# Value matmuls ahead of projections, a down projection in two parts, and output projections in halves: a two-layer program on one core

## The chip, the cores and the metric

One Trainium2 chip (trn2), one of its cores. The metric is the time of one execution in device microseconds. Engines are named PE (TensorE; PEld is its weight load), DVE (VectorE), ACT (ScalarE), POOL (GpSimd) and SP (SyncE).

## What is computed

Input x is 8 batches x 512 tokens x 128, float32. Two layers, each `x = x + s * silu(f)` with xn = layernorm(x):

- First layer: s is attention over 16 heads of size 8 (layernorm, qkv projection, q and k divided by their norms, softmax over 512 keys, output projection, residual); f is a mixture of 8 experts with a capacity, top-1, 128 to 512 to 128.
- Second layer: s is a recurrent attention, 16 heads of 64, in segments of 64 tokens. A segment has softmax attention within itself and reads a memory matrix that the earlier segments of its batch have built; a sigmoid gate mixes both, and an output projection follows. f is a gated FFN (128 to 352 to 128) whose activations and weights are rounded blockwise to a 4-bit float grid.

```python
att_dot = softmax(q @ k.T * scale) @ v
att_mem = (sq @ mem) / (sq @ z)          # sq = elu(q) + 1
mem = mem + sk.T @ v                     # sk = elu(k) + 1
y = (gate * att_mem + (1 - gate) * att_dot) @ Wout.T
```

## The kernel before, in words

All x stays in SBUF. An early part normalises, routes tokens, runs the experts and turns weights. Then come two parts.

**First layer, in stages.** `stage(nxt, attn, prev, prev2)` is one block of four engine programs, closed by a barrier of all engines. It works on up to four batches at once: projects qkv of batch nxt, runs softmax attention of the batch in hand, finishes the first layer of prev and runs the second layer's FFN of prev2. There are 11 stages: nxt alone; attention with nxt (two stages, starting at 282.86 and 334.77); a loop `Fori` with all four roles, five times (386.03 to 676.48); attention, prev and prev2 without nxt (676.48); and two without attention. Stages are told apart in the trace by turn_qk (line 789).

Attention has 32 steps m, eight for each group of four heads. The order on PE is written out: in step m `scores(m + 2)` (line 806, waits for exp(m)), then whatever a table puts there (gate_up, turns, qkv, down), then `values(m)` in odd steps (line 820, waits for exp(m)). ACT does exp(m) (line 966) in each step, then, at steps 8, 16 and 24, copies bank 4, the finished output of a group, to o_sb (line 970, waits for the values of the step before), then other work of the tables. PSUM banks 0 to 3 hold scores, 4 the output, 5 turned outputs; 6 and 7 are shared by qkv, gate_up, turned hidden values, the down projection, xn1 and xq. Other work by step: gate_up tiles 0 to 3 at 2, 4, 6, 8 on PE (line 833), their tanh on ACT two steps later (line 983); turned outputs of attention at 12; qkv tiles at 15, 17, 18, 19 (line 902); turned hidden values at 17, 20, 21 (line 931) and their copies two steps later; down projection, 24 matmuls, at 23 (line 938), its tanh at 24 (line 1005); xn1 turned at 25 (line 918), copied at 27 (line 990); high parts of q and k on ACT at 25 and 26 (line 998); xq turned at 31 (line 948).

DVE's queue is one fixed order: copies of qk, gated tiles (lines 1058, 1061) with division and rounding to the 4-bit grid (lines 141 to 163), s0, `keep_qkv` (lines 1050, 1052) between the steps of x1, a Newton iteration for 1/norm, xn1, division of xq, `finish_ffn` (line 1076), `low_part(0)` (line 1083, waits for high part 0), rounding of xq, `low_part(1)`, norm_o. POOL scales q and k (line 1033), which ACT's high part waits for.

**Second layer, in segments.** 64 segments m, 8 a batch, n = m % 8; two segments are a tile pair. While a batch is attended, the projections of the next (fills K, Q and V in banks 1, 0, 1, three a segment, lines 1334 and 1327) are made, so the last batch (m = 56 to 63) has none. PE per segment: turn_k (1353), spread_gate of the last segment (1372), turn_probs (1388), fill, memory_rows of the last segment (1381), new_memory (1399), fill, scores(m + 1) (1347), values(m) (1409), fill, turn_att(m - 1) (1424), and in odd segments `out_rows_of` (1432, 16 instructions in the trace), the output projection of a tile pair in bank 7. `scores(m + 1)` at n = 7 waits for ACT's copies of all Q and K fills (line 1491). `spread_gate` writes banks 6 and 7, so it waits for y_scaled, DVE's reading of bank 7:

```python
if m >= 3:
    pe.wait_ge(a.y_scaled, (m + 1) // 2 - 1)
```

DVE per segment: `scale_rows` (1654) in even ones, scaled_memory (1607), sk (1675), `finish_rows` (1658), memory_values (1613, 1617), add_segment (1636, 1640, 1646), less_maximum of the next segment (1585, 1589), softmax_values (1594, 1598), keep_v (1578), positive_q (1662). ACT copies turned attention in four pieces (`place_att`, 1500). POOL adds att_mem (1553) and spreads the gate (1547). SP stores v, loads it back and stores the output.

## Time and profile before

| what | us |
|---|---|
| median of 3 runs | 1392.96 |
| lowest, highest | 1390.50, 1395.71 |
| profiled execution, its own time | 1391.78 |
| its span in the trace | 1390.1 |
| mean granted PE clock | 0.942 |
| PE busy | 1136.6 (82%) |
| PEld busy | 686.3 (49%) |
| DVE busy | 860.2 (62%) |
| ACT busy | 804.7 (58%) |
| POOL busy | 224.4 (16%) |

The span runs from the first to the last instruction of one execution; 1.7 us of the execution's own time lie around it. Times in rows are from the span's start. "Clock" is the granted TensorE clock, 1.00 for 2.4 GHz and 0.50 for 1.2 GHz, as the mean of a stretch. A timeline row has start, duration, engine, line, operation, output and inputs, and in brackets how long the engine was idle ahead of it and who ended that.

### The profile page before, as it was taken

The page shows a single profiled execution, that of the slowest core. Times are in us where ns is not written, and L with a number is a line of the kernel's source. Part 1 is how long each engine was busy: PE and PEld are TensorE (multiplying, and loading weights), DVE is VectorE, ACT ScalarE, POOL GpSimd, SP SyncE. Part 2 cuts the span into 40 slices and gives each one's busy share as a digit, 9 for nine tenths or more (in the row PEclk, how much of TensorE's full clock was granted, in tenths as well). Part 3 has the DMA queues.
Part 4 walks back from the last instruction along what each step waited for, and adds up shares of the span by engine and source line. Part 5 has one row for each costly group of instructions (what it writes and reads, how often), then busy time and mean ns, then how long its engine had stood idle before and what let it go on. Part 6 is the DMA issues. An engine that isn't in the chain of part 4 may idle for free. (4 is left out here: it accounts for less than half of the span.)

```text
span 1390.1 us, 35676 instructions
## 1 busy us (share of the span) xinstructions
PE 1136.6 (82%) x14369; PEld 686.3 (49%) x14369; DVE 860.2 (62%) x2181; ACT 804.7 (58%) x1337; POOL 224.4 (16%) x238
## 2 busy tenths in 40 slices
PE   6539979377788979889786489999999999999976
PEld 5325767122233333333334246666666666666665
DVE  6771131324577868677667526777777777777785
ACT  1203334077777777777771126666666666666674
POOL 3006200102111120111101001212121212121221
PEclk9999999688999999999995599999999999999998
DMA  9301301000000000000000023232323232222220
GB/s 271 85 0 40 82 20 36 13 1 13 3 15 8 7 14 0 14 8 7 15 1 15 0 57 84 66 71 64 70 64 71 64 70 64 68 67 69 65 52 8
DMA packets 179553, 60.46 MB, mean 43 GB/s; under 512 B 145256, under 2 KB 176338, under 8 KB 179408
## 3 DMA queue, kind: packets, MB, share of 16 engines
q1 hardware_dynamic: 177360, 54.71, 15.9%
q0 software_dynamic: 2048, 3.71, 1.0%
q8 instruction: 104, 1.70, 0.5%
q14 instruction: 41, 0.34, 0.1%
HBM read 33.30 MB, written 25.56 MB: 42 GB/s over the span
## 5 line engine op out<-in xcount | busy, mean ns | idle before, releaser
L966 ACT ACTIVATE probs<-ps 128x1024 f32<-128x1024 f32 x256 | 252.7, 1030 | 21.5 <-PE ps L806 20.9
L820 PE MATMUL ps<-probs,v_aug 128*32 128x512 f32 x1024 | 145.8, 643 | 1.3 <-ACT probs L966 0.8
L1553 POOL TENSOR_TENSOR att<-att,att_mem 128x512 f32<-128x512 f32 x56 | 71.5, 1276 | 390.0 <-DVE att_mem L1617 390.0
L806 PE MATMUL ps<-qk_t 32*128 32x512 f16 x512 | 97.3, 401 | 44.3 <-ACT probs L966 41.5
L806 PEld LDWEIGHTS ps<-qk_t 32*128 32x128 f16 x512 | 23.3, 91 | 181.5 <-ACT probs L966 109.0
L500 ACT ACTIVATE x<-ps,b_t 128x512 f32<-128x512 f32 (+2 forms) x88 | 50.3, 585 | 100.4 <-PE ps L446 99.2
L1500 ACT ACTIVATE att_t<-ps 64x256 f32<-64x256 f32 x256 | 95.9, 375 | 12.2 <-PE ps L1424 7.5
L1505 ACT ACTIVATE prob<-prob 128x512 f32<-128x512 f32 x64 | 40.4, 631 | 80.2 <-DVE prob L1589 80.2
L1517 ACT ACTIVATE sk<-ps 128x512 f32<-128x512 f32 x64 | 38.2, 597 | 72.7 <-PE ps L1353 72.1
L1334 PE MATMUL ps<-xn_t_all,wq_t 128*64 128x256 f32 x512 | 70.6, 397 | 8.7 <-ACT att_t L1500 3.6
L1585 DVE TENSOR_REDUCE smax<-ps 128x8 f32<-128x512 f32 x64 | 44.2, 690 | 49.9 <-PE ps L1347 49.9
L833 PE MATMUL ps<-wgu_t,xq_t 128*128 128x352 f32 x128 | 55.1, 560 | 23.1 <-DVE ffn_h L1061 21.1
L1334 PE MATMUL ps<-xn_t_all,wk_t 128*64 128x256 f32 x512 | 70.3, 396 | 4.4 <-PEq L1231 3.6
L1327 PE MATMUL ps<-wv_t,xn_t_all 128*128 128x512 f32 x128 | 72.0, 645 | 0.0
L456 PEld LDWEIGHTS ps<-w,x 128*128 128x128 f32 x536 | 63.1, 192 | 5.6 <-issue 3.3
L1432 PE MATMUL ps<-wo_t,att_t 128*128 128x128 f32 x512 | 64.2, 280 | 1.7 <-ACT att_t L1500 1.7
L456 PE MATMUL ps<-w,x 128*128 128x128 f32 x536 | 63.2, 275 | 0.0
L1432 PEld LDWEIGHTS ps<-wo_t,att_t 128*128 128x128 f32 x512 | 61.3, 196 | 2.1 <-ACT att_t L1500 2.1
L1578 DVE TENSOR_TENSOR v_stage<-ps,one_less_gate 128x512 f32<-128x512 f32 x64 | 43.6, 681 | 22.4 <-PE ps L1327 19.8
L1607 DVE TENSOR_TENSOR mem_g<-ps,mem 128x512 f32<-128x512 f32 x56 | 38.5, 688 | 26.8 <-PE ps L1372 26.8
L1347 PE MATMUL ps<-k_t,q_t 64*64 64x64 f32 x2048 | 45.4, 225 | 10.8 <-ACT q_t L1491 9.1
L1347 PEld LDWEIGHTS ps<-k_t,q_t 64*64 64x64 f32 x2048 | 36.8, 135 | 34.1 <-issue 34.0
(272 smaller groups left out, 2406.5 us busy)
## 6 DMA issues: line engine op xcount, KB each, us to landing
vd<-v_stage SPq DMA_DIRECT2D x256, 64.0 KB, 2.0
v_rows<-vd SPq DMA_DIRECT2D x256, 64.0 KB, 2.5
xs<-zeros SPq DMA_DIRECT2D x1, 2240.0 KB, 10.5
rows<-xs SPq DMA_DIRECT2D x7, 320.0 KB, 5.0
ys<-rows SPq DMA_DIRECT2D x7, 320.0 KB, 2.5
x<-in_L_attn_x SPq DMA_DIRECT2D x8, 256.0 KB, 4.6
x_b<-in_L_attn_x SPq DMA_DIRECT2D x8, 256.0 KB, 2.9
out<-x_all SPq DMA_DIRECT2D x32, 64.0 KB, 2.1
```

Of the source, the lines that this page charges most:

```text
L456: mm = pe.matmul(bank[4 + c % 2][:, i * P:(i + 1) * P], hid[:, (FB * c + f) % (2 * FB), i * P:(i + 1) * P], w2[:, e, f, :], start=(f == 0) ...
L500: act.activation(hid[:, u % (2 * FB), 0:cols.shape[1]], bank[u % FB][:, 0:cols.shape[1]], ACT.Relu, bias=b1_t[:, e * FB + f:e * FB + f + 1 ...
L806: mm = pe.matmul(bank[2 * (m % 2) + k], qk_t[rows_j, g, 1, kb * P:(kb + 1) * P], qk_t[rows_j, g, 0, :], start=True, stop=True)
L820: mm = pe.matmul(bank[4][32 * j:32 * j + 32, :], v_aug[:, kb, g * HG + j, :], probs0[:, (m - 1 + j // 2) % 4, j % 2 * TOK:(j % 2 + 1) * TO ...
L833: mm = pe.matmul(bank[6 + k][:, 0:INTER], xq_t[:, i * P:(i + 1) * P], wgu_t[:, k, :], start=True, stop=True)
L966: act.activation(probs0[:, m % 4, :], ps[:, 2 * (m % 2):2 * (m % 2) + 2, :].rearrange("p a n -> p (a n)"), ACT.Exp, scale=SCALE0).then_inc ...
L1327: pe.matmul(fill_bank(b, p), xn1_t_all[:, b * TOK + f // 2 * P:b * TOK + (f // 2 + 1) * P], wv_t[:, f % 2 * 512:(f % 2 + 1) * 512], start= ...
L1334: mm = pe.matmul(fill_bank(b, p)[HALVES[h], k * 256:(k + 1) * 256], (wq_t, wk_t)[what][:, c * DK:(c + 1) * DK], halves, start=True, stop=True)
L1347: mm = pe.matmul(bank[2 + g][HALVES[h ^ g], j * DK:(j + 1) * DK], q_t[HALVES[h], b % 2, n, 2 * j + g, :], k_t[HALVES[h], b % 2, n, 2 * j + ...
L1432: mm = pe.matmul(bank[7][:, 0:P], att_t[:, i % 2, c].rearrange("p m g u -> p (m g u)"), wo_t[:, c, :], start=(c == 0), stop=(c == CH // 2 ...
L1500: act.activation(att_t[HALVES[h], m // 2 % 2, :, m % 2, g:HEADS1:2, :].rearrange("p c m u -> p m c u"), turned[HALVES[g], :, h], ACT.Copy) ...
L1553: g.tensor_tensor(att[:, m % 2], att[:, m % 2], att_mem[:], ALU.add).then_inc(a.att_done, 1)
```

## The change

In the first layer: `values(15)` and `values(23)` are issued right after the step's scores, ahead of a qkv tile and of the down projection; the tanh of gate tile 2 is moved on ACT from step 8 to 7; the down projection is two parts at steps 23 and 24, its tanh at 26; xn1 is turned at 27 and copied at 28; the high parts are at 27 and 29. In the second layer: at n = 7 with fills, values(m) go ahead of scores(m + 1); in the last batch the output projection of a tile pair is made in two halves, each ahead of a segment's values, in bank 1 (the last one in bank 2), its reading by DVE moves behind softmax_values, and spread_gate waits for y_scaled no more. No arithmetic is added or left out.

```diff
@@ -747,6 +747,8 @@
         GATE_UP_AT = (2, 4, 6, 8)
+        GATE_TANH_AT = (4, 6, 7, 10)
+        VALUES_FIRST = (15, 23)
         SQUARES_AT = 21
...
@@ -868,6 +870,8 @@
                             scores(pe, m + 2)
+                        if attn and m in VALUES_FIRST:
+                            values(pe, m)
                         if m == 0 and prev is not None:
...
@@ -909,7 +913,7 @@
                             gate_up(pe, GATE_UP_AT.index(m))
-                        if m == 25 and prev is not None:
+                        if m == 27 and prev is not None:
                             pe.wait_ge(s.s0_done, 1)
...
@@ -931,9 +935,9 @@
                                 mm.then_inc(s.hq_turned, 1)
-                        if m == 23 and prev2 is not None:
+                        if m in (23, 24) and prev2 is not None:
                             pe.wait_ge(s.hq_t_done, 3)
-                            for i in range(TT):
+                            for i in range(2 * (m - 23), 2 * (m - 23) + 2):
                                 for k, (i0, w) in enumerate(IB):
...
@@ -947,7 +951,7 @@
                             mm.then_inc(s.xq_turned, 1)
-                        if attn and m % 2 == 1:
+                        if attn and m % 2 == 1 and m not in VALUES_FIRST:
                             values(pe, m)
...
@@ -977,20 +981,20 @@
                             act.activation(tanh0[:], moe[:], ACT.Tanh, scale=0.5).then_inc(s.tanh_done, 1)
-                        if m - 2 in GATE_UP_AT and prev2 is not None:
-                            i = GATE_UP_AT.index(m - 2)
+                        if m in GATE_TANH_AT and prev2 is not None:
+                            i = GATE_TANH_AT.index(m)
                             act.wait_ge(s.gu_done, i + 1)
...
                             act.activation(flat_n, flat_qk, ACT.Square).then_inc(s.squared, 1)
-                        if m == 27 and prev is not None:
+                        if m == 28 and prev is not None:
                             act.wait_ge(s.xn1_turned, 1)
                             act.activation(xn1_t_all[:, bass.ds(prev * TOK, TOK)], bank[7], ACT.Copy).then_inc(s.xn1_t_done, 1)
-                        if 25 <= m < 27 and nxt is not None:
-
-                            a = m - 25
+                        if m in (27, 29) and nxt is not None:
+
+                            a = (m - 27) // 2
                             act.wait_ge(s.scaled, 1)
...
@@ -1000,8 +1004,8 @@
                                 act.activation(hq_t[0:w, k, :], bank[HQ_BANK[k]][0:w, :], ACT.Copy).then_inc(s.hq_t_done, 1)
-                        if m == 24 and prev2 is not None:
-                            act.wait_ge(s.down_done, 1)
+                        if m == 26 and prev2 is not None:
+                            act.wait_ge(s.down_done, 2)
                             act.activation(ffn[:], bank[6], ACT.Tanh, scale=0.5).then_inc(s.dtanh_done, 1)
...
@@ -1274,6 +1278,12 @@
+        IN_BANK_7 = (SEGMENTS - NSEG) // 2 - 2
+        Y_PARTS = range(CH // 4), range(CH // 4, CH // 2)
+
+        def y_bank(i):
+            return 7 if i <= IN_BANK_7 else 1 if i < TILE_PAIRS - 1 else 2
+
         def has_memory(m):
...
@@ -1365,7 +1375,7 @@
                         pe.wait_ge(a.att_mem_done, rows_so_far(m) - 1)
-                    if m >= 3:
+                    if 3 <= m < SEGMENTS - NSEG:
                         pe.wait_ge(a.y_scaled, (m + 1) // 2 - 1)
...
@@ -1425,13 +1435,16 @@
-                def out_rows_of(i):
+                def out_rows_of(i, pieces=range(CH // 2)):
...
                     pe.wait_ge(a.att_t_done, 8 * (i + 1))
-                    for c in range(CH // 2):
-                        mm = pe.matmul(bank[7][:, 0:P], att_t[:, i % 2, c].rearrange("p m g u -> p (m g u)"), wo_t[:, c, :],
+                    if i > IN_BANK_7:
+                        pe.wait_ge(a.y_scaled, i)
+                    for c in pieces:
+                        mm = pe.matmul(bank[y_bank(i)][:, 0:P], att_t[:, i % 2, c].rearrange("p m g u -> p (m g u)"), wo_t[:, c, :],
                                        start=(c == 0), stop=(c == CH // 2 - 1))
-                    mm.then_inc(a.y_done, 1)
+                    if pieces[-1] == CH // 2 - 1:
+                        mm.then_inc(a.y_done, 1)
...
@@ -1462,18 +1475,23 @@
                         fill(b + 1, A_SEGMENT * n + 1)
-                    if m + 1 < SEGMENTS:
+                    if m + 1 < SEGMENTS and not (filling and n == NSEG - 1):
                         scores(m + 1)
+                    if m >= SEGMENTS - NSEG + 1:
+                        out_rows_of((m - 3) // 2, Y_PARTS[(m - 3) % 2])
                     values(m)
+                    if filling and n == NSEG - 1:
+                        scores(m + 1)
                     if filling:
...
                         turn_att(m - 1)
-                    if m >= 3 and m % 2 == 1:
+                    if 3 <= m < SEGMENTS - NSEG and m % 2 == 1:
                         out_rows_of(m // 2 - 1)
...
                 spread_gate(last)
+                out_rows_of(TILE_PAIRS - 2, Y_PARTS[1])
                 memory_rows(last)
...
@@ -1651,7 +1669,7 @@
                         v.wait_ge(a.out_done, i)
-                    v.scalar_tensor_tensor(y_ffn[:], ffn_all[:, i, :], 0.5, bank[7][:, 0:P], ALU.mult, ALU.mult).then_inc(a.y_scaled, 1)
+                    v.scalar_tensor_tensor(y_ffn[:], ffn_all[:, i, :], 0.5, bank[y_bank(i)][:, 0:P], ALU.mult, ALU.mult).then_inc(a.y_scaled, 1)
...
@@ -1667,14 +1685,14 @@
                     b, n = m // NSEG, m % NSEG
-                    if m >= 4 and m % 2 == 0:
+                    if 4 <= m <= SEGMENTS - NSEG and m % 2 == 0:
                         scale_rows(m // 2 - 2)
...
                                            ALU.add, ALU.max).then_inc(a.sk_done, 1)
-                    if m >= 4 and m % 2 == 0:
+                    if 4 <= m <= SEGMENTS - NSEG and m % 2 == 0:
                         finish_rows(m // 2 - 2)
...
@@ -1682,12 +1700,15 @@
                     softmax_values(m)
+                    if m > SEGMENTS - NSEG and m % 2 == 0:
+                        scale_rows(m // 2 - 2)
+                        finish_rows(m // 2 - 2)
                     if b + 1 < BATCH:
...
                         positive_q(m)
+                scaled_memory(SEGMENTS - 1)
                 scale_rows(TILE_PAIRS - 2)
-                scaled_memory(SEGMENTS - 1)
                 finish_rows(TILE_PAIRS - 2)
```

## Rows read from the trace of the kernel before

**Rows 1.** stretches of four stages: us, PE busy (instructions), clock, DMA, GB/s

```profile
502.28:560.40 58.12, 49.16 (x324) 0.97 0.03 9
676.48:730.38 53.90, 45.21 (x312) 0.97 0.04 10
282.86:334.77 51.91, 40.05 (x249) 0.83 0.00 1
334.77:386.03 51.26, 40.49 (x273) 0.90 0.04 10
```

**Rows 2.** timeline, 517 to 520 us, ACT, then DVE, then PE

```profile
517.91 0.60 ACT L970 ACTIVATE o_sb<-ps 128x512 f32<-128x512 f32 x1 [1.80 <-PE ps L820]
516.88 0.89 DVE L145 TENSOR_TENSOR ffn_h<-ffn_h,qrecip 128x704 f32<-128x704 f32 x1
518.89 0.52 DVE L1058 SCALAR_TENSOR_TENSOR ffn_t<-ffn_t,ps 128x352 f32<-128x352 f32 x1 [1.12 <-ACT ffn_t L983]
520.02 1.45 PE L833 MATMUL ps<-wgu_t,xq_t 128*128 128x352 f32 x4 [1.86 <-DVE ffn_h L1061]
```

**Rows 3.** timeline, 529 to 537 us, PE, ACT, PE, DVE

```profile
529.33 0.91 PE L902 MATMUL ps<-qkv_t,h_t 128*128 128x384 f32 x2
531.31 0.60 ACT L970 ACTIVATE o_sb<-ps 128x512 f32<-128x512 f32 x1 [1.93 <-PE ps L820]
532.88 0.39 PE L806 MATMUL ps<-qk_t 32*128 32x512 f16 x2 [1.31 <-ACT probs L966]
536.74 0.42 DVE L1050 TENSOR_TENSOR qk<-ps,qkv_b 128x256 f32<-128x256 f32 x1 [1.29 <-PE ps L902]
```

**Rows 4.** timeline, 543 to 550 us, PE, ACT, PE

```profile
543.08 2.94 PE L938 MATMUL ps<-wd_t,hq_t 128*128 128x128 f32 x24
547.08 0.60 ACT L970 ACTIVATE o_sb<-ps 128x512 f32<-128x512 f32 x1 [3.15 <-PE ps L820]
549.14 0.39 PE L806 MATMUL ps<-qk_t 32*128 32x512 f16 x2 [1.80 <-ACT probs L966]
```

**Rows 5.** timeline, end of that stage and start of the next, DVE, PE

```profile
554.85 0.69 DVE L163 TENSOR_TENSOR xq<-xq,qscale_x 128x512 f32<-128x512 f32 x1
556.48 0.66 PE L948 MATMUL ps<-ident,xq 128*128 128x128 f32 x4
560.40 1.07 PE L789 MATMUL ps<-ident,parts 128*128 128x128 f16 x16 [2.10 <-PEq L1176]
```

**Rows 6.** timeline, clock low, PE; then ACT at two stage starts

```profile
550.51 1.93 PE L820 MATMUL ps<-probs,v_aug 128*32 128x512 f32 x8
339.45 5.68 ACT L966 ACTIVATE probs<-ps 128x1024 f32<-128x1024 f32 x6
389.85 3.87 ACT L966 ACTIVATE probs<-ps 128x1024 f32<-128x1024 f32 x4
```

**Rows 7.** timeline, ACT in the first attention stage

```profile
323.10 1.06 ACT L998 ACTIVATE parts<-qk_n 128x1024 f16<-128x1024 f32 x1 [2.20 <-POOL qk_n L1033]
```

**Rows 8.** timeline around a batch boundary of the second layer, PE, DVE

```profile
1315.22 0.69 PE L1347 MATMUL ps<-k_t,q_t 64*64 64x64 f32 x32 [1.30 <-ACT q_t L1491]
1319.70 0.29 DVE L1654 SCALAR_TENSOR_TENSOR y_ffn<-ffn_all,ps 128x128 f32<-128x128 f32 x1 [0.27 <-PE ps L1432]
```

**Rows 9.** stretches of two segments: us, busy of PE, PEld, DVE, ACT, POOL, clock

```profile
1332.97:1339.11 6.14, 4.75 (x151) 3.59 (x149) 4.87 (x12) 4.51 (x10) 1.85 (x2) 1.00 0.19 45
1339.11:1346.87 7.76, 6.47 (x165) 5.51 (x165) 7.07 (x15) 5.69 (x11) 1.85 (x2) 1.00 0.20 46
```

**Rows 10.** timeline, last 16 us, DVE, then PE

```profile
1375.53 0.29 DVE L1654 SCALAR_TENSOR_TENSOR y_ffn<-ffn_all,ps 128x128 f32<-128x128 f32 x1 [1.58 <-PE ps L1432]
1376.68 0.69 DVE L1607 TENSOR_TENSOR mem_g<-ps,mem 128x512 f32<-128x512 f32 x1 [0.87 <-PE ps L1372]
1380.87 1.08 PE L1424 MATMUL ps<-ident,att 128*128 128x128 f32 x4 [2.65 <-POOL att L1553]
1383.62 3.78 PE L1432 MATMUL ps<-wo_t,att_t 128*128 128x128 f32 x16 [1.67 <-ACT att_t L1500]
```

## The prediction

> **What bounds the kernel now.** I read the granted clock and the waits first, then the timeline of one stage of the first layer, engine by engine, then the second layer in stretches of one segment. In the first layer five of the eight attention stages are one loop body and last 58.1 us each, PE busy 49.2 of them at a clock of 0.97; the eighth lasts 53.9, the first two 51.9 and 51.3 [rows 1]. No engine is full. PE, ACT and DVE hand the bound to each other, and what is to be seen in a stage is where two of them stand still together. I find three such places in the third loop stage (502.28 to 560.40), and they repeat in each of the five.
>
> One: at step 8 ACT waits 1.80 us for the value matmuls ahead of the o_sb copy, and the gate tanh of tile 2 is queued behind that copy; so DVE, done with the division at 517.77, waits 1.12 for it, and PE's gate_up(3) waits 1.86 for DVE [rows 2]. Two: at step 16 ACT waits 1.93 for values(15), which PE issues behind the first qkv matmuls (0.91), and PE then waits 1.31 for exp(17); DVE is idle 1.29 for the third qkv tile [rows 3]. Three: at step 24 ACT waits 3.15 for values(23), which stand behind the whole down projection (24 matmuls, 2.94 us); PE then idles 1.80 before scores(27) [rows 4].
>
> The second layer is PE's: seven times, once at each batch boundary, PE waits 1.30 for ACT's copy of the last Q fill before it may form the next scores; DVE is later idle 0.27 before y_ffn [rows 8]. In the last batch the fills are gone and DVE sets a segment's length: 6.14 us without an output projection, 7.76 with one [rows 9]. The tail is a chain with nothing beside it [rows 10].
>
> **The change, part by part.**
>
> *Gate tanh 2 at step 7.* It leaves the queue behind o_sb. It now waits for gate_up(2), which PE issues one step before, and exp(8) starts after it, later than before, while o_sb still waits for values(7), which end about then. DVE can take tile 2 when its division ends, at 517.77 in place of 518.89 [rows 2]: all of DVE's queue, and gate_up(3) behind it, moves 1.1 earlier, I take **1.2** as PE and DVE overlap slightly. No less than 0 (exp(8) is put back at worst by what o_sb waited for anyway), no more than the 1.86.
>
> *values(15) ahead of qkv.* ACT's copy is released one qkv tile earlier, at most 0.9. But qkv tile 1 waits for DVE's keep of tile 0, and DVE is without a gap there after the first place's 1.2. So of 0.9 only some 0.1 reaches DVE's queue (its keep of tile 2 follows PE by 1.29 idle now [rows 3]); ends 0 and 0.9. DVE's queue is then **1.3** early.
>
> *values(23) ahead, down projection in halves, high parts and xn1 later.* ACT gets its copy some 3 us sooner [rows 4], the rest of the steps 24 to 31 follows, and the second half of the down projection (1.47) hides beside exp(25) and exp(26). High parts at 27 and 29 end before DVE asks for them, as it first has xn1, its division and the rest of the FFN to do. What is late next is DVE: its xq chain ends at 554.85 + 0.69 = 555.54 and PE turns xq at 556.48, 0.94 later [rows 5]. DVE has gained only 1.3, so the end of the stage gains 1.3 + 0.94, **2.3** us, not 4. Without its cover (DVE late by 1 us more) this part is worth 1.3.
>
> *The clock.* In this stage the clock falls after the idle 1.80 and the value matmuls at 550.51 take 1.93, while ACT is continuously busy, so that fall costs nothing now. The change takes that idle away and leaves PE idle about 2.1 us before it turns xq, in addition to the 2.10 at the seam of two stages [rows 5]; between them lie only four transposes and eight value matmuls, some 1.6 us (0.66 and about half of 1.93). This is emptier than the stretch ahead of today's fall. If the clock goes to its lower level (1.2 GHz) there, the transposes take 1.08 in place of 0.66 [rows 5, 10] and the value matmuls up to 1.93 in place of half of it: 1.4 us on the path that ends the stage. If it falls at the start of the next stage, I compare two starts: at the low clock ACT reaches the run of exponentials at 339.45, 4.68 after the start at 334.77; at the high one at 389.85, 3.82 after 386.03 [rows 1, 6]: 0.86. One fall costs 0.9 to 1.4, two 2.3, none 0. I take **1.6**, between one and two. Each loop stage then gains 0.7, the five 3.5; ends 0 (2.3 lost) and 11.5.
>
> The Trainium skill (TensorE: Matmul & The Clock Gate, "Why this matters for your kernels") warns that idle gaps between bursts of matmuls bring the clock back down. By its advice alone one closes gaps and gains; by that the fall ahead of 550.51 would go and, as the seam's 2.10 made no fall of its own in this stage, nothing would take its place, and the five stages would give 11.5. That the trace shows: in this stage the gap of 1.80 was followed by a fall and that of 2.10 was not, so gap length alone doesn't decide here.
>
> *The eighth stage* has the same first wait and the same 3.15, but no qkv and little on DVE. It gains the 1.2 and part of the 3.15; ends 1.2 and 4.3, I take **3.0**, near the upper end, because DVE has room. *The first attention stage* loses a wait of ACT of 2.20 for the scaled q and k [rows 7], since the high part is asked for two steps later, and has the gain of values(15) undiluted: ends 0.9 and 3.1, **2.5**. *The second* ends with DVE's xq chain: 0.85 gained by values(15), as much lost to a low clock at its end: 0, ends -0.9 and 1.4. *The two stages without attention* keep their order: 0. First layer: 3.5 + 3.0 + 2.5 = **9.0**.
>
> *Second layer, seven boundaries.* The value matmuls run in the 1.30 of idle; the scores start when they do now, so DVE's maximum isn't earlier. PE reaches turn_k some 0.6 sooner, but the gate's spread waits for y_scaled, and DVE only has 0.27 of idle to give [rows 8]. 7 x 0.27 = **1.9**; ends 0 and 4.2. keep_v and the V fill behind the later scores lose nothing, as the scores' time is ACT's.
>
> *Last batch.* A half projection goes ahead of values(m), where PE waits for DVE anyway; banks 1 and 2 carry it, so the gate's spread in bank 7 doesn't wait for y_scaled. A segment is 6.14; two are 12.28, plus y_ffn and its addition, twice 0.29 [rows 10], 12.86 against 13.90 [rows 9]. Three such pairs: **3.1**; ends: half the product (half of 16 matmuls, 3.78 / 4 = 0.95 at the upper level [rows 10]) displaces each of seven values, and 3.5 is lost; or 5. The copies of att_t that a half waits for (place_att) end just as the scores do, so nearly nothing queues there.
>
> *Tail.* Gone from DVE's chain: waits of 1.58 and 0.87 and y_ffn 0.29, 2.74; added: 0.95 ahead of the last values, and 0.5 for the previous tile's rows: **1.3**; ends 0 and 2.7. The last four transposes and 16 matmuls ran at the low clock (1.08, 3.78) [rows 10]; the idle of 2.65 ahead stays, so I leave them. Second layer: **6.3**.
>
> Sum against the profiled execution: 1391.78 - 9.0 - 6.3 = 1376.5. It lies 1.2 under the median of the three runs, well within their spread (1390.50 to 1395.71), and I forecast **1376.5**.
>
> **The rivals.** *The clock stays up at the seams.* For it: five stages pass the seam's 2.10 at full clock. Against: the new gap before xq lies close ahead. Gives 8.0 more in the loop and about 1 around it: 1367.5.
>
> *The halves and the seams eat most.* Two falls per stage (2.3, all of the loop's gain, so 3.5 back) and no gain in the last batch's pairs (3.1 back): 1376.5 + 6.6 = 1383.
>
> *Slower: the clock stays low into the stages.* One mechanism, at the seams: the first attention stage runs at 0.83 and the third loop stage at 0.97 [rows 1]. At 0.83, 0.14 of 58 us is a lost 8.1 us of PE cycles; with PE busy 85% some 6.9 on the path, less the 2.3 gained, 4.6 a stage. It decides once a stage loses over 2.3 plus the 2.4 that each of the five must yield to use up the rest of the gain (3.0 + 2.5 + 6.3 = 11.8 over five). Fully met: 5 x 4.6 - 11.8 = 11 slower, 1403. For it: the second attention stage, at 0.90, didn't recover at once either [rows 1]. Against: PE is busy nearly throughout steps 2 to 28, and a single fall recovered in each loop stage.
>
> *The change does nothing that counts*: another wait (DVE's qkv keeps, ACT's exp(8) after the tanh) takes each place, 1388 to 1392.
>
> **How the numbers follow.** Forecast 55%, clock stays up 17%, most eaten 19%, slower 4%, nothing 5%. The range for 8 in 10 goes from 1366 to 1386: it takes in the first three, but for the case of halves and seams at their worst. About 0.5% of the time, 7 us, is what a measurement can tell: faster is under 1386. Of the 19% some 4 lie above that: faster 0.87, same 0.09, slower 0.04.
>
> **What would show it.** Right: in a loop stage gate_up(3) without its 1.86, the o_sb copy of step 24 without 3.15, and stage starts 56 to 57.5 us apart; PE idle about 2 us before it turns xq, DVE without a gap from the third qkv tile on; a low clock at the seams. In the second layer still a wait of some 0.6 of the scores at the seven boundaries, segments of the last batch at 6.1 and 6.7 us, y_ffn without waits. Wrong: a stage over 58 or under 55.5 us; DVE waiting for the high part; value matmuls of the last batch that DVE waits for; a segment with half a projection over 7 us.

## The result, and the profile after

| what | before | after |
|---|---|---|
| median of 5 runs, us | 1392.96 | 1378.28 |
| lowest, highest | 1390.50, 1399.12 | 1377.07, 1387.98 |
| profiled execution, its span | 1391.78, 1390.1 | 1387.98, 1386.3 |
| mean granted PE clock | 0.942 | 0.927 |
| PE, DVE, ACT busy | 1136.6, 860.2, 804.7 | 1154.6, 860.1, 805.9 |

The ratio is 0.9903, with an interval of 0.9881 to 0.9926: 14.7 us faster than the kernel before on the same chip. The profiled execution of after is the slowest of its five runs, 9.7 over the median, so its rows tell which waits went and which came, and the medians tell what that is worth. In it DVE and ACT are busy as long as before; PE is busy 18 us longer with the same matmuls, at a lower clock. Its mean granted clock of 0.927 is the lowest of the five (the others have 0.932 to 0.935), so the usual price is smaller, but all five lie under the 0.942 of the profile of before. That is the price of this change, and most of what follows is about it.

First the stages, as the distances between the first turn_qk of one stage and of the next; the last three rows end where PE begins the next part. Each column is one profiled execution; the experiments named are explained below.

| stage, us | before | after | e1 | e3 | e4 | e6 | e10 |
|---|---|---|---|---|---|---|---|
| first attention stage | 51.9 | 48.0 | 48.8 | 51.7 | 50.4 | 48.4 | 51.1 |
| second | 51.3 | 52.5 | 51.1 | 50.7 | 51.3 | 53.6 | 51.1 |
| five of the loop | 290.5 | 295.0 | 292.3 | 290.5 | 313.2 | 282.9 | 293.5 |
| eighth | 53.9 | 54.6 | 50.2 | 51.2 | 55.2 | 49.6 | 52.2 |
| two without attention | 75.5 | 74.3 | 74.6 | 75.4 | 73.8 | 74.5 | 75.8 |
| second layer | 584.2 | 579.2 | 584.0 | 582.3 | 582.8 | 576.6 | 588.4 |

Stretches of after: two loop stages and the eighth stage, then two segments of the last batch, with the columns of [rows 1, 9]:

```profile
440.03:500.39 60.36, 53.12 (x325) 21.38 (x325) 44.65 (x107) 43.97 (x54) 9.42 (x8) 0.88 0.03 8
500.39:558.76 58.37, 51.46 (x324) 21.71 (x325) 44.35 (x107) 43.90 (x54) 9.40 (x8) 0.92 0.03 9
678.19:732.74 54.55, 49.72 (x313) 19.69 (x313) 31.62 (x70) 40.68 (x50) 5.31 (x5) 0.87 0.04 10
1330.24:1336.28 6.04, 5.72 (x159) 4.54 (x157) 5.63 (x12) 4.77 (x11) 1.85 (x2) 1.00 0.20 46
1336.28:1342.87 6.59, 5.77 (x157) 4.57 (x157) 6.11 (x15) 5.09 (x11) 1.84 (x2) 1.00 0.24 54
```

The waits are gone or shorter and these loop stages aren't: 58.37 and 60.36 against 58.12 [rows 1], at a clock of 0.92 and 0.88 in place of 0.97. Only the first of the five is shorter, 56.80 at 0.97. The timeline of after says where. PE of the third loop stage and, from 558.76 on, the start of the fourth, then ACT, then DVE:

```profile
518.27 1.45 PE L835 MATMUL ps<-wgu_t,xq_t 128*128 128x352 f32 x4 [0.43 <-DVE ffn_h L1065]
...
530.28 0.39 PE L808 MATMUL ps<-qk_t 32*128 32x512 f16 x2 [0.47 <-ACT probs L970]
...
553.77 1.03 PE L952 MATMUL ps<-ident,xq 128*128 128x128 f32 x4 [1.97 <-DVE xq L163]
554.73 1.94 PE L822 MATMUL ps<-probs,v_aug 128*32 128x512 f32 x8
558.76 1.07 PE L791 MATMUL ps<-ident,parts 128*128 128x128 f16 x16 [2.10 <-PEq L1180]
...
560.49 1.70 PE L791 MATMUL ps<-ident,parts 128*128 128x128 f16 x16
...
564.76 1.93 PE L822 MATMUL ps<-probs,v_aug 128*32 128x512 f32 x8
...
567.17 2.71 PE L835 MATMUL ps<-wgu_t,xq_t 128*128 128x352 f32 x4
...
517.37 0.60 ACT L974 ACTIVATE o_sb<-ps 128x512 f32<-128x512 f32 x1
...
528.72 0.60 ACT L974 ACTIVATE o_sb<-ps 128x512 f32<-128x512 f32 x1 [1.08 <-PE ps L822]
...
542.23 0.60 ACT L974 ACTIVATE o_sb<-ps 128x512 f32<-128x512 f32 x1
...
534.91 0.42 DVE L1054 TENSOR_TENSOR qk<-ps,qkv_b 128x256 f32<-128x256 f32 x1 [1.21 <-PE ps L906]
...
553.02 0.69 DVE L163 TENSOR_TENSOR xq<-xq,qscale_x 128x512 f32<-128x512 f32 x1
```

Against the rows of before: gate_up(3) waits 0.43 where it waited 1.86, and the o_sb copy of step 8 waits for nothing where it waited 1.80 [rows 2]; the copy of step 16 waits 1.08, not 1.93 [rows 3]; that of step 24 waits for nothing, not 3.15 [rows 4]. PE's wait at step 16 is 0.47 for 1.31, and DVE's wait for the third qkv tile 1.21 for 1.29 [rows 3]. Each is what the change was to do. The new place is the end of the stage: PE is idle 1.97 before it turns xq and 2.10 at the seam, and the granted clock is low at both. The transposes take 1.03 for 0.66 [rows 5], and eight value matmuls 1.94 right after the first gap and 1.93 in the next stage; gate_up takes 2.71 where it takes 1.45 at the upper level.

The second layer, the last batch boundary on PE and DVE, and the tail on DVE and PE:

```profile
1311.83 0.70 PE L1419 MATMUL ps<-v_rows,prob_t 64*64 64x65 f32 x32
1313.20 0.69 PE L1357 MATMUL ps<-k_t,q_t 64*64 64x64 f32 x32 [0.67 <-ACT q_t L1509]
...
1317.32 0.28 DVE L1672 SCALAR_TENSOR_TENSOR y_ffn<-ffn_all,ps 128x128 f32<-128x128 f32 x1
...
1374.28 0.29 DVE L1672 SCALAR_TENSOR_TENSOR y_ffn<-ffn_all,ps 128x128 f32<-128x128 f32 x1
...
1377.67 0.63 PE L1434 MATMUL ps<-ident,att 128*128 128x128 f32 x4 [2.65 <-POOL att L1571]
1379.98 3.64 PE L1444 MATMUL ps<-wo_t,att_t 128*128 128x128 f32 x16 [1.68 <-ACT att_t L1518]
```

The values (0.70) stand in the old idle time, the scores' wait is 0.67 for 1.30, and y_ffn waits for nothing, where it waited 0.27 [rows 8] and, in the tail, 1.58 [rows 10]. A pair of segments lasts 6.04 + 6.59 = 12.63, against 13.90 [rows 9].

### The profile page after: what moved, and what is told of

Same layout as the page of the kernel before. It is cut to its first block and busy times, and to the rows that moved or that the text cites. A ratio compares the mean times of both kernels' runs of the same rounds, so it can differ in the third digit from the quotient of the medians.

```text
span 1386.3 us, 35685 instructions
## 1 busy us (share of the span) xinstructions
PE 1154.6 (83%) x14369; PEld 696.2 (50%) x14369; DVE 860.1 (62%) x2181; ACT 805.9 (58%) x1337; POOL 224.7 (16%) x238
## 5 line engine op out<-in xcount | busy, mean ns | idle before, releaser
L822 PE MATMUL ps<-probs,v_aug 128*32 128x512 f32 x1024 | 148.7, 655 | 1.4 <-ACT probs L970 1.4
L808 PE MATMUL ps<-qk_t 32*128 32x512 f16 x512 | 100.1, 412 | 24.8 <-ACT probs L970 22.6
L1603 DVE TENSOR_REDUCE smax<-ps 128x8 f32<-128x512 f32 x64 | 44.2, 690 | 51.3 <-PE ps L1357 50.6
```

The costliest lines, as they stand in the source:

```text
L808: mm = pe.matmul(bank[2 * (m % 2) + k], qk_t[rows_j, g, 1, kb * P:(kb + 1) * P], qk_t[rows_j, g, 0, :], start=True, stop=True)
L822: mm = pe.matmul(bank[4][32 * j:32 * j + 32, :], v_aug[:, kb, g * HG + j, :], probs0[:, (m - 1 + j // 2) % 4, j % 2 * TOK:(j % 2 + 1) * TO ...
```

## The experiments

All are timed against the kernel before on the same chip. "Under before" is the difference of the two medians; the ratio's interval stands beside it. Medians of the kernel before were 1394.04 (e1 to e4), 1394.39 (e5 to e8) and 1394.75 (e9 to e12).

**e1, the first layer's part alone.** The diff of stage() with the second layer of before.

```diff
+        GATE_TANH_AT = (4, 6, 7, 10)
+        VALUES_FIRST = (15, 23)
...
-                        if m == 23 and prev2 is not None:
+                        if m in (23, 24) and prev2 is not None:
...
-                        if m == 24 and prev2 is not None:
+                        if m == 26 and prev2 is not None:
```

> The first layer's part alone. Theory A (DVE's queue sets the end of a loop stage, and low clock at the seams takes back 1.6 us of each 2.3): 9 us under the kernel before, from 5 to 12, and the runs spread by several us, as the seams meet the clock at different places. Rival B (the clock doesn't matter): 17 us under it. Rival C (all the gain is the second layer's): 0 to 3 us.

Measured: 1385.30, ratio 0.9929 [0.9914, 0.9944], 8.7 under before. The sum of the forecast for this layer was 9.0. The column e1 of the table shows that it came from other stages than forecast: 3.1 in the first attention stage, 3.7 in the eighth, 0.9 in the two without attention, and nothing that the loop shows against the profile of before (292.3 for 290.5). But that profile is at the low end: three kernels below that keep the old first layer (e2, e8, e9) have loops of 293.9 in their profiled executions. The loop gained some 1.6 against those. In the profile of the whole change even the eighth stage gained nothing (54.6 at a clock of 0.87), which in e1 gave 3.7; that is one execution, and the slowest.

**e2, the second layer's part alone.** The other half of the diff.

```diff
-                    if m + 1 < SEGMENTS:
+                    if m + 1 < SEGMENTS and not (filling and n == NSEG - 1):
                         scores(m + 1)
+                    if m >= SEGMENTS - NSEG + 1:
+                        out_rows_of((m - 3) // 2, Y_PARTS[(m - 3) % 2])
                     values(m)
+                    if filling and n == NSEG - 1:
+                        scores(m + 1)
```

> The second layer's part alone. Theory A (seven boundaries give 0.27 us each, the last batch about 3 and its tail 1.3): 6 us under the kernel before, from 4 to 8, with the first layer's stages as before (58.1 us each). Rival C (the gain of the change is mostly here): 12 us or more.

Measured: 1388.64, ratio 0.9966 [0.9951, 0.9981], 5.4 under before; its second layer lasts 577.6 in the trace, against 584.2. With e1's 8.7 the two parts give 14.1, and the whole change gave 14.7: no effect of the two layers on each other is seen, though each of these differences is uncertain by 2 to 3 us.

**e3, the tanh of gate tile 2 alone.**

```diff
-                        if m - 2 in GATE_UP_AT and prev2 is not None:
-                            i = GATE_UP_AT.index(m - 2)
+                        if m in GATE_TANH_AT and prev2 is not None:
+                            i = GATE_TANH_AT.index(m)
```

> The tanh of gate tile 2 at step 7 alone, all else as before. Theory A: six stages shift by 1.1 to 1.2 us each after step 8 and keep their shape to the end, the seam idle stays 2.1 and the clock falls at step 26 as before, where it costs nothing: 7 us under the kernel before, PE idle ahead of the fourth gate_up falls from 1.86 to about 0.5. Rival D (DVE's late queue or a new wait of exp(8) takes it back): 0 to 3 us.

Measured: 1389.78, ratio 0.9966 [0.9951, 0.9981], 4.3 under before, less than expected. Two of its loop stages, and the start of the second of them on PE:

```profile
443.37:501.27 57.90, 50.62 (x324) 21.14 (x325) 44.27 (x107) 43.73 (x54) 9.47 (x8) 0.94 0.03 9
501.27:560.22 58.95, 51.73 (x325) 21.16 (x325) 44.28 (x107) 43.72 (x54) 9.40 (x8) 0.91 0.03 8
```

```profile
501.27 1.71 PE L790 MATMUL ps<-ident,parts 128*128 128x128 f16 x16 [2.10 <-PEq L1177]
```

A stage is 57.9, not 56.9: the clock is 0.94 where it was 0.97, and turn_qk, which takes 1.07 at the upper level, takes 1.71 right after the seam. Even this small step loses most of its 1.2 a stage to the clock; the eighth stage gains 2.7.

**e7, values(15) ahead alone.**

```diff
+        VALUES_FIRST = (15,)
...
-                        if attn and m % 2 == 1:
+                        if attn and m % 2 == 1 and m not in VALUES_FIRST:
                             values(pe, m)
```

> values(15) ahead of the qkv tile alone. Theory A: in the loop stages DVE's queue is without a gap there and takes 0.1 us of the 0.9, so five stages give about nothing to 0.5 each by PE and ACT; the first two attention stages 0.85 each: 1 to 4 us under the kernel before. Rival: a full 0.85 in seven stages, 6 us.

Measured: 1390.97, ratio 0.9976 [0.9963, 0.9988], 3.4 under before. In the profile the wait of the o_sb copy at step 16 falls to 1.09, three loop stages in a row last 58.0 as before, and the first attention stage gains 1.0. In a loop stage DVE's queue doesn't use what ACT has gained, as forecast. Where the rest of the 3.4 comes from, these rows don't tell.

**e4, the group around step 23 alone**: values(23) ahead, the down projection in two parts, xn1 and the high parts later. The tanh and values(15) are as before.

```diff
+        VALUES_FIRST = (23,)
...
-                        if m == 25 and prev is not None:
+                        if m == 27 and prev is not None:
...
+                            for i in range(2 * (m - 23), 2 * (m - 23) + 2):
...
-                        if 25 <= m < 27 and nxt is not None:
+                        if m in (27, 29) and nxt is not None:
```

> values(23) first, the down projection in two parts, and the later xn1 and high parts alone; tanh, values(15) and the second layer as before. Theory A: DVE's queue isn't moved, so a loop stage gains only the 0.94 us between the end of the rounding of xq and its turn on PE, and PE now idles 2 us there, so that the clock is low at the seams for 1.6 us: a loop stage is 0.7 us longer, the eighth stage 2 and the first attention stage 2 shorter, in all within 3 us of the kernel before. Rival B (the 3.15 us wait of ACT is gained): 12 us or more under it.

Measured: 1404.96, ratio 1.0068 [1.0051, 1.0084]: **10.9 slower**, which neither theory had. A loop stage of e4, then its PE from the end of the stage before to step 11:

```profile
569.00:633.87 64.87, 56.23 (x324) 21.86 (x325) 44.90 (x107) 44.44 (x54) 9.39 (x8) 0.84 0.03 8
```

```profile
564.00 1.03 PE L952 MATMUL ps<-ident,xq 128*128 128x128 f32 x4 [1.97 <-DVE xq L163]
564.97 1.94 PE L822 MATMUL ps<-probs,v_aug 128*32 128x512 f32 x8
569.00 1.07 PE L791 MATMUL ps<-ident,parts 128*128 128x128 f16 x16 [2.10 <-PEq L1180]
...
590.26 1.59 PE L835 MATMUL ps<-wgu_t,xq_t 128*128 128x352 f32 x4 [1.86 <-DVE ffn_h L1065]
...
596.31 1.94 PE L822 MATMUL ps<-probs,v_aug 128*32 128x512 f32 x8
```

The clock is low in three places of a stage: at the turn of xq, after the seam, and after gate_up(3) has waited its 1.86, which without the earlier tanh is still there. This is the mechanism of the slower rival, the clock that stays low into the stages, in one part of the change. The three parts alone give -4.3, -3.4 and +10.9, in sum 3.2 slower; together they give 8.7 faster (e1). So the group of step 23 costs 10.9 alone and nothing beside the other two (8.7 less 4.3 and 3.4 leaves a gain of 1.0, within the noise). In e1 the earlier tanh has taken the third gap away, and this is the likely reason; the group with the tanh alone wasn't run.

**e5 and e6, after with the gaps filled.** Matmuls whose output nobody reads are added in two places: e5 has two of 352 columns ahead of the turn of xq, e6 also one after the last values of a stage.

```diff
                         if m == 31 and prev is not None:
+                            if attn and nxt is not None:
+                                pe.wait_ge(s.xn1_t_done, 1)
+                                for _ in range(2):
+                                    pe.matmul(bank[7][:, 0:INTER], ident[:], wgu_t[:, 0, :], start=True, stop=True)
...
+                    if attn and prev is not None:
+                        pe.matmul(bank[7][:, 0:INTER], ident[:], wgu_t[:, 0, :], start=True, stop=True)
```

> The changed kernel with two added matmuls (0.72 us each at the high clock) on PE at step 31, in the idle ahead of the turn of xq, in the six stages that have it; their output is read by nobody. Theory A (the emptiness around the turn of xq makes the clock fall, on the path): the turn of xq and values(31) run at the high clock, fewer low stretches, 3 us under the changed kernel, 1 to 6. Rival B (the clock is no cost here): no gain, or 1 us slower.

> As before this, and one more added matmul after values(31), in the idle of the seam. Theory A: low stretches at the stage starts go too, loop stages come to 55.7 to 56 us each, 8 us under the changed kernel, 4 to 10. Rival B: no gain, or 1 to 3 us slower, for added work.

Measured: e5 1377.18, ratio 0.9872 [0.9852, 0.9891]; e6 **1370.09**, ratio 0.9822 [0.9798, 0.9847]. Against the median of after that is 1.1 and 8.2 less; against their own kernel before they are 17.2 and 24.3 under, where after is 14.7 under, so 2.5 and 9.6 less. The intervals of e5 and of after overlap, so e5's gain isn't told from nothing; e6's doesn't overlap with that of after. Two loop stages of e6, and PE at the end of the second:

```profile
439.79:495.70 55.91, 49.98 (x330) 20.65 (x331) 44.28 (x107) 43.80 (x54) 9.43 (x8) 1.00 0.03 9
495.70:551.61 55.91, 49.98 (x330) 20.64 (x330) 44.27 (x107) 43.80 (x54) 9.42 (x8) 1.00 0.03 9
```

```profile
545.69 1.45 PE L949 MATMUL ps<-wgu_t,ident 128*128 128x352 f32 x4
547.73 0.66 PE L956 MATMUL ps<-ident,xq 128*128 128x128 f32 x4 [0.59 <-DVE xq L163]
548.32 1.06 PE L822 MATMUL ps<-probs,v_aug 128*32 128x512 f32 x8
549.31 0.86 PE L961 MATMUL ps<-wgu_t,ident 128*128 128x352 f32 x2
551.61 1.07 PE L791 MATMUL ps<-ident,parts 128*128 128x128 f16 x16 [1.44 <-PEq L1186]
```

The gap before xq is 0.59, that at the seam 1.44, and the clock is 1.00: four loop stages last 55.9 each. The fifth isn't held, it has 59.27 at a clock of 0.91, so something of this gain is still open. With the first gap filled alone, e5's clock still falls behind the seam's 2.10, and by the medians most of the time doesn't come back. Its profile shows more of it: the loop lasts 285.9, against 282.9 in e6 and 292.3 in e1, which has after's first layer without filling. The two readings don't agree, and what the first filling is worth alone stays open. Nothing was taken away from DVE or ACT, and 2.3 us of matmuls were added per stage (1.45 + 0.86), so what came back is the clock's. The Trainium skill (TensorE: Matmul & The Clock Gate, "Why this matters for your kernels") advises against idle gaps between bursts of matmuls, but for longer ones than these: e6 agrees with the advice, and gaps of 1.97 and 2.10 followed by the lower clock show that it reaches further here than the page says.

**e10, e4 with both fillings.** The edit is that of e4 and that of e6.

> The step 23 group alone again (the kernel that was 11 us slower than before), now with two added matmuls ahead of the turn of xq and one after values(31). Theory A' (its loop stages of 65 us are the 57.2 that DVE's queue allows, plus matmuls at a low clock): loop stages of 57.0 to 57.6, no low stretch at their ends or starts, the run 10 to 17 us under the kernel before. Rival E (the group itself has a wait that makes a stage 65 us): stages stay over 62 and the run above the kernel before.

Measured: 1394.01, ratio 0.9993 [0.9981, 1.0006], short of what was expected: the filling gives e4's 11 us back, and no more. Two of its loop stages, and gate_up(3) in the second:

```profile
503.01:560.21 57.20, 49.88 (x331) 20.66 (x331) 44.36 (x107) 43.98 (x54) 9.43 (x8) 1.00 0.03 9
560.21:618.98 58.77, 51.46 (x331) 20.96 (x331) 44.44 (x107) 44.09 (x54) 9.43 (x8) 0.97 0.03 8
```

```profile
577.95 2.33 PE L835 MATMUL ps<-wgu_t,xq_t 128*128 128x352 f32 x4 [1.86 <-DVE ffn_h L1071]
```

The stage at full clock lasts 57.20, which is 0.9 under 58.1: what this group gives by itself. In the other the clock falls in the gap that is left, the 1.86 ahead of gate_up(3), and 1.6 us are lost. The rival, that the stages stay over 62 in spite of the filling, is excluded, but the run isn't told from before, where 10 to 17 us less were expected; only part of that shows in these stages.

**e11, e3 with the seam filled.** One matmul of 352 columns after the last values.

> The tanh alone, with one added matmul after values(31) of each stage with prev. Theory A': the tanh gives 1.2 a stage, and the 57.9 us stages of the run without the filling are 56.9 plus 0.9 of low clock at the next stage's start; now 56.9 to 57.1 each, the run 3 to 6 us under the one without filling, so 8 to 10 under the kernel before. Rival D (the tanh gives only 0.2 us a stage, the clock is no part of it): stages stay at 57.9.

Measured: 1388.01, ratio 0.9961 [0.9943, 0.9979], 6.7 under its before, where e3 was 4.3 under: 2.5 more. The two intervals overlap, so the filling's share isn't told from nothing, and it is less than expected. Its loop stages are 58.04, not shorter than e3's, which is the number of the rival that leaves the clock out. ACT in one of them at steps 24 and 29, then PE at steps 26 to 30:

```profile
488.56 0.60 ACT L973 ACTIVATE o_sb<-ps 128x512 f32<-128x512 f32 x1 [3.15 <-PE ps L821]
...
497.40 1.94 ACT L969 ACTIVATE probs<-ps 128x1024 f32<-128x1024 f32 x2 [0.80 <-PE ps L807]
...
491.52 1.30 PE L821 MATMUL ps<-probs,v_aug 128*32 128x512 f32 x8
...
494.88 1.94 PE L821 MATMUL ps<-probs,v_aug 128*32 128x512 f32 x8
...
497.29 1.91 PE L821 MATMUL ps<-probs,v_aug 128*32 128x512 f32 x8
```

The seam's fall is gone, and the one after the idle 1.80 of step 26, which is still there as values(23) stand behind the down projection, has become longer, so that it now reaches the value matmuls of step 29. The rival's mechanism isn't what the rows show: the stage starts at 444.98, so its o_sb copy of step 24 comes 43.58 after the start, 1.22 sooner than the 44.80 of the same stage of before (444.14 to 488.94). The tanh's 1.2 is whole there, and it is lost behind it, where ACT, without a gap in before, waits 0.80 for scores that PE makes at the lower clock. Filling one gap while another stays brought no gain that can be told from nothing.

**e12, e6 with more filling.** One matmul of 128 columns more at each place, and the second place in the first attention stage too.

```diff
+                                pe.matmul(bank[7][:, 0:P], ident[:], wgu_t[:, 0, 0:P], start=True, stop=True)
...
-                    if attn and prev is not None:
+                    if attn:
+                        pe.matmul(bank[7][:, 0:P], ident[:], wgu_t[:, 0, 0:P], start=True, stop=True)
```

> The changed kernel with the filling of both places, and one more matmul of 128 columns (about 0.27 us) at each of them, and at the end of the first attention stage too. Theory A': the last low stretches of the loop and of the first attention stage's end go, 1 to 4 us under the kernel with three added matmuls, 1366 to 1369, with loop stages of 55.9. Rival (the added work delays the turn of xq or the barrier): loop stages of 56.1 or more and no gain.

Measured: 1374.17, ratio 0.9856 [0.9836, 0.9875], 4 over e6, with intervals that just overlap; there was no gain, as the rival had it. PE at the end of one of its stages:

```profile
549.84 0.66 PE L957 MATMUL ps<-ident,xq 128*128 128x128 f32 x4 [0.37 <-DVE xq L163]
...
553.93 1.07 PE L791 MATMUL ps<-ident,parts 128*128 128x128 f16 x16 [1.42 <-PEq L1188]
```

The added work lies ahead of the barrier, so a stage becomes at least 56.1 for 55.91, and the clock still falls now and then (56.88 at a clock of 0.97 in the second loop stage). Why it falls here, with smaller gaps than e6 has, is open. The added work explains little of the 4: in the two profiles the loops differ by 0.6 (283.5 and 282.9), while 1.8 lie ahead of the first attention stage and 3.4 in the second layer, whose code is the same in both.

**e8, the last batch's halves and the tail alone; e9, the batch boundaries alone.** The two halves of e2.

> The output projections in halves in the last batch alone. Theory A: the last batch's segments go from 6.1 and 7.8 us to 6.1 and 6.7, and the tail loses two waits: 4.4 us under the kernel before, from 3 to 6. Rival (halves displace the value matmuls): 0 to 1.5 us.

> The second layer's order at n = 7 (value matmuls ahead of the scores that wait for the Q fill) alone. Theory A: the wait of the scores falls from 1.30 to 0.67 seven times, but DVE has only 0.27 to give: 1.9 us under the kernel before in the second layer, 1 to 3. Rival F (PE sets the time there): 7 times 0.6, 4.2 us.

Measured: e8 1391.32, ratio 0.9975 [0.9961, 0.9990], 3.1 under before, the low end of what was expected; e9 1394.18, ratio 0.9993 [0.9979, 1.0006], 0.6 under before and not told from nothing. One boundary of e9 on PE:

```profile
1315.71 0.70 PE L1409 MATMUL ps<-v_rows,prob_t 64*64 64x65 f32 x32
1317.08 0.69 PE L1347 MATMUL ps<-k_t,q_t 64*64 64x64 f32 x32 [0.67 <-ACT q_t L1493]
```

The wait is what was forecast, and from the scores to the gate's spread it takes 4.55 for 4.91 before, 0.36 a boundary. Seven of those would be 2.5, and the second layer of e9's profile is 1.9 shorter (582.3 for 584.2), which says little, as e3 and e10, with the old second layer, have 582.3 and 588.4. The medians show 0.6, and their interval reaches from 2.9 under to 0.8 over. So the boundaries are worth between nothing and 2.9.

## Why the prediction was right in the sum, and where its steps were off

*The forecast of 1376.5* is 1.8 under the median of 1378.28. Both sums hold as sums: 9.0 forecast for the first layer and 8.7 measured, 6.3 for the second and 5.4 measured. Inside the first there are two misses that cancel, and that they do is luck: the loop stages, its largest term, gave less than half of what was forecast.

*The waits.* All four went as forecast: gate_up(3), o_sb at steps 8 and 24, and xq, which PE waits 1.97 for where 2.1 was forecast. *The 2.3 us of a loop stage* were 1.3 for DVE's earlier queue and 0.94 for the slack before xq. Where the clock is held this can be read by itself: 57.20 (e10) is the second alone, 58.1 - 0.94 = 57.2, and 55.91 (e6) is both, 58.1 - 2.3 = 55.8. e7 shows that values(15) adds nothing to a loop stage.

*The clock, 1.6 a loop stage*, is the term that was too small. The stages of e1 last 58.45 in the mean, those of after 59.0, against 55.91 with the clock held: the two gaps cost 2.5 to 3.1. I had taken a value between one fall and two; the traces show both, at xq and behind the seam, and the second can hold for some 10 us, not for a few instructions, as it does in the profile of after at the starts of the second and the fourth loop stage and of the eighth. By the prediction's own sign of being wrong, a stage over 58 us, this step missed: four of the five loop stages of after last 58.4 to 60.4. So the loop gave little: in the profiles of e1 and of before nothing, against the 293.9 of the other profiles of the old first layer 1.6, in place of 3.5. This is half of the rival "the halves and the seams eat most"; its other half, no gain in the last batch, did not come.

*What made up for it*: the first attention stage gave 3.1 (2.5 forecast), the eighth 3.7 (3.0), and the two without attention 0.9, where I had 0. Why these last gave anything, though their order is unchanged, I didn't test; the mean granted clock over them is 0.59 in before and 0.61 in e1 and after.

*The second layer.* In the traces each term is larger than forecast: a boundary 0.37 (0.27), a pair 13.90 - 12.63 = 1.27 (1.04), and the tail, from the memory rows of segment 62 to the last y_ffn, 17.72 before and 15.37 after, 2.35, of which the upper level of the clock at the last transposes (0.63 for 1.08) and a little at the 16 matmuls is 0.6 (1.3 forecast in all). That would be 8.8 (2.6 + 3.8 + 2.35); the layer gained 5.0 in the profile of after, and 5.4 in e2's medians. Stops of PE told of below take 3.6 in the profile of after and 1.3 in that of before, 2.3 of the missing 3.8. The loss lies in the last batch: from its first turn_k to the end it lasts 70.6 in before, 69.3 in after and 65.2 in e6, which has the same second layer as after and no stop over 0.68 there. One segment, that with the longest stop and the low clock behind it, takes 9.53 in after and 6.04 in e6. Without such stops the second layer gives 7.5 (e6), so this term was, if anything, forecast too small. Second layers that are alike still differ by several us from one profile to the next.

*The rivals.* "The clock stays up at the seams" (1367.5) isn't what the change does, but it is what e6 makes of it: 1370.09. "The change does nothing" is excluded by the ratio. "The clock stays low into the stages" didn't decide for the whole change; e4 shows that it was closer than its chance of 4 in 100 says, since one part of the change does it alone, and costs 10.9.

*What isn't settled.* The runs of after spread from 1377.07 to 1387.98, and its profile shows loop stages from 56.8 to 60.4 whose waits are alike and whose clock is not (0.97 to 0.88). What decides in a stage whether the clock falls once or for long isn't shown here. How much of e6's gain a useful piece of work in the same two gaps would bring wasn't tried.

## What to carry to other kernels

A wait taken away ahead of the engine that bounds a stage leaves that time as idle somewhere behind it, and on PE this idle time has a price of its own: count the gaps that a stage has after the change, and what PE does between them, before summing the gains. Parts of a change can have the wrong sign alone and the right one together (-4.3, -3.4, +10.9, together -8.7), so a part isn't judged by itself where its cost is a clock that other parts hold up. Where two short gaps are left and can't be closed, a few matmuls that nobody needs can keep the clock up (8 to 10 us here). It paid where both gaps of a stage were covered and no third was left (e6), and not where one stayed (e10, e11).

## What the runs showed of the hardware that I had not expected

**Gaps of about 2 us can be followed by a fall.** PE idle 1.97 and 2.10, with 2.97 us of matmuls between them, is followed by up to 10 us at 1.2 GHz, and in e4 an idle 1.86 is followed by another fall. The length of one gap doesn't decide it: in the stage of before, the same 1.86 and 2.10 were passed at the upper level [rows 2, 5]. And 2.3 us of additional matmuls shorten a stage by 2.5 to 3.1.

**PE stops inside a run of like matmuls, with no wait to name.** PE of after in the last batch:

```profile
1323.13 0.57 PE L1419 MATMUL ps<-v_rows,prob_t 64*64 64x65 f32 x21 [0.92 <-issue]
...
1355.70 0.46 PE L1419 MATMUL ps<-v_rows,prob_t 64*64 64x65 f32 x14 [0.84 <-issue]
...
1362.19 0.34 PE L1357 MATMUL ps<-k_t,q_t 64*64 64x64 f32 x6 [1.80 <-issue]
1362.46 1.74 PE L1444 MATMUL ps<-wo_t,att_t 128*128 128x128 f32 x8
```

The same in e8:

```profile
1367.63 0.34 PE L1353 MATMUL ps<-k_t,q_t 64*64 64x64 f32 x6 [2.07 <-issue]
```

and the longest of before:

```profile
1365.61 0.45 PE L1347 MATMUL ps<-k_t,q_t 64*64 64x64 f32 x11 [0.69 <-issue]
```

A group of 32 matmuls of one instruction form stands still between its 26th and 27th for 1.80 us, and the clock is low after it: eight matmuls of the output projection take 1.74, and 1.16 elsewhere in the tail (and 1.16 after e8's stop of 2.07). Four profiles of kernels with the halves have such a stop (after 1.80, e2 1.52, e8 2.07, e12 1.60); of the other two, e5's longest in its last batch is 1.00 and e6's 0.68. Part of what the second layer was to gain went there. The traces name a candidate: all 29 stops of over 0.4 us inside a run of like matmuls, in the second layers of all 14 profiles, end 2.3 to 3.0 us after a 16 KB packet of the queue that loads instructions (q8) has started. In the profile of after such moments are only some 11% of that time, so chance doesn't give this: PE seems to wait for its own instructions. No run was made to move these packets, so the cause isn't shown by experiment.
